# Tiles of fc1 inside the last attention units of a transformer block

### What is the reference?

```python
mod = silu(c) @ ada_w.T + ada_b          # shift, scale, gate for attention and for the MLP
h = modulate(rmsnorm(x, g1), scale_msa, shift_msa)
q, k, v = split(h @ qkv_w.T + qkv_b);  q, k = rmsnorm(q, qg), rmsnorm(k, kg)
o = softmax(q * 36**-0.5 @ k.T) @ v
x = x + tanh(gate_msa) * (o @ proj_w.T + proj_b)
h2 = modulate(rmsnorm(x, g2), scale_mlp, shift_mlp)
m = gelu(h2 @ fc1_w.T + fc1_b) @ fc2_w.T + fc2_b
x = x + tanh(gate_mlp) * m
```

### What was edited?

Both stages become one program block: `mlp_stage` returns its loads, tiles and engine programs, and the attention stage calls them. The fc1 tiles of pairs 0 to 3 of block 0 stand in and between the three slots without qkv and the last projection. The weights of pairs 2 to 8 are loaded to where the qkv weights lay, the first of them once the last qkv matmul is done. For this the rows of batches 0 and 1 are made ready one unit or more earlier, batch 1 through buffers of its own, and the weights of pairs 0 and 1 are split in batch 31. The rows of batches 2 and 3 are loaded after the last store of x1; batch 2 is squared, transposed and modulated at pairs 3, 4 and 5 of block 0 instead of 1, 3 and 4, batch 3 at 5, 6 and 7 instead of 4, 6 and 7.

```diff
@@ SyncE
             def batch(b, early):
+                if isinstance(b, int) and b == B - 1:
+                    sp.wait_ge(qkv_done, 4 * B)
+                    mlp.load_fc1_b(sp)
+                    for n in (2, 3):
+                        mlp.load_w1(sp, n)
                 if early == 2:
                     x1_out_of(b - 2)
...
             batch(B - 1, 2)
+            for n in (4, 5):
+                mlp.load_w1(sp, n)
             x1_out_of(B - 2)
             load_rows(B - 1)
+            mlp.load_w1(sp, 6)
+            mlp.store_g(sp, 0, 0)
+            for n in (7, 8):
+                mlp.load_w1(sp, n)
+            mlp.store_g(sp, 0, 1)
             x1_out_of(B - 1)
-            sp.wait_ge(x1_out, 16 * B)
+            mlp.sync(sp)
@@ TensorE, slot(b, g, early, parity, run)
+                if not run and g < 2:
+                    mlp.fc1_tile(pe, 0, g, 0)
                 if two:
                     scores(u)
+                if not run:
+                    mlp.fc1_tile(pe, 0, g, 1 if g < 2 else 0)
...
+                    if g == 3 and isinstance(b, int) and b == B - 1:
+                        second_transposed()
...
             slot(B, 2, 2, 0, run=False)
+            mlp.fc1_tile(pe, 0, 2, 1)
             o_transposed(B - 1)
+            mlp.fc1_tile(pe, 0, 3, 0)
             project(B - 1, 0, 14)
+            mlp.fc1_tile(pe, 0, 3, 1)
+            mlp.tensor(pe)
@@ ScalarE
+                if g == 3 and isinstance(b, int) and b == B - 1:
+                    act.wait_ge(x_t, B + 2)
+                    act.wait_ge(h_split, B + 1)
+                    for k in range(ACT_BLOCKS):
+                        modulate(B + 1, k)
+                    h_hi_of(B + 1, 1)
...
+                if isinstance(b, int) and b == B - 1:
+                    if g == 0:
+                        square_second()
+                    if g < EARLY:
+                        tile_hi(g)
...
             slot(B, 0, 2, 0, run=False)
+            mlp.w1_hi_of(act, 2)
             slot(B, 1, 2, 0, run=False)
+            mlp.w1_hi_of(act, 3)
+            for t in range(2):
+                mlp.gelu(act, 0, 0, t)
             slot(B, 2, 2, 0, run=False)
             ot_hi_of(B - 1)
-            for m in range(EARLY):
-                tile_hi(m)
+            for t in range(2):
+                mlp.gelu(act, 0, 1, t)
+            mlp.w1_hi_of(act, 4)
+            mlp.scalar(act)
@@ VectorE
+                if isinstance(b, int) and b == B - 1:
+                    if g == 1:
+                        guard_second()
+                    if g == 2:
+                        scale_second()
+                    if g < EARLY:
+                        tile_lo(g)
...
             slot(B, 0, 2, 0, run=False)
+            mlp.w1_lo_of(dve, 2)
             slot(B, 1, 2, 0, run=False)
+            mlp.w1_lo_of(dve, 3)
             slot(B, 2, 2, 0, run=False)
             ot_lo_of(B - 1)
-            h_lo_of(B + 1, 1)
-            for m in range(EARLY):
-                tile_lo(m)
+            for n in range(2):
+                mlp.g_sums(dve, 0, n)
+            mlp.w1_lo_of(dve, 4)
             gate_of(B - 1)
             last_x1()
+            mlp.vector(dve)
@@ fc1_tile: what a tile of block 0 waits for
+        if blk == 0 and t == 0:
             if n < EARLY:
+                pe.wait_ge(done.early_split, n + 1)
+                pe.wait_ge(done.qk_scaled, 4 * B - 1 + n)
+                pe.wait_ge(done.v_left, 4 * B - 1 + n)
+                pe.wait_ge(done.h_hi_made, B + 2)
             else:
+                pe.wait_ge(w1_split, n - EARLY + 1)
+            if n == 2:
+                pe.wait_ge(done.exp_done, 4 * HG * B)
+            if n == 3:
+                pe.wait_ge(gelu_done, 4)
@@ SyncE, the MLP's own program
+        sp.wait_ge(done.x1_out, 16 * B)
+        sp.wait_ge(done.x_t, B + 2)
+        sp.wait_ge(done.h_split, B + 2)
+        for b in (2, 3):
+            load_x(b)
@@ x_plan: square, transpose, modulate of batches 2 and 3
-            places = ((1, 3, 4), (4, 6, 7)) if blk == 0 else ...
+        steps = ((3, 4, 5), (5, 6, 7)) if blk == 0 else ...
```

More of the change, by code:

```diff
@@ L19 @@
 from contextlib import ExitStack
+from dataclasses import dataclass
 import concourse.bass as bass
@@ L89, in build, with mlp, w1, w2_front @@
         early_pairs = [w1_pair(nc, keep_sb, n) for n in range(EARLY)]
+        places = Places(next_at(), early_at, h2_at)
+        def mlp(done, x_rows, x_normed, x_scratch):
+            return mlp_stage(nc, whole, fc1_w, fc1_tail, fc1_bt, fc2_w, gate2_d, gb2_d, x1_d, x1g_d, g_d, out, coef,
+                             ident, minus_half, h2_hi, h2_lo, early_pairs, places, done, x_rows, x_normed, x_scratch)
         attention_stage(nc, x, cond_t, g1, g2, qkv_wt, qkv_b, qg, kg, proj_wt, proj_b, fc2_b, ada_wt, ada_b,
                         fc1_w, fc1_tail, gate1_d, gate2_d, gb2_d, x1_d, coef, ident, minus_half,
-                        h2_hi, h2_lo, early_pairs)
-        mlp_stage(nc, fc1_w, fc1_tail, fc1_bt, fc2_w, gate2_d, gb2_d, x1_d, x1g_d, g_d, out, coef, ident, minus_half,
-                  h2_hi, h2_lo, early_pairs, early_at, h2_at)
+                        h2_hi, h2_lo, early_pairs, places, mlp)
+@dataclass
+class Places:
+    base: int
+    early: int
+    h2: list
+    W1 = 9216
+    W2 = 16128
+    H = 20480
+    G = 7168
+    C = 7 * T * 4
+    ROWS = MP - EARLY
+    def w1(self, n):
+        return self.base + (n - EARLY) * self.W1
+    def w2_front(self, i):
+        return self.base + self.ROWS * self.W1 + i * self.W2
+    def g(self, i):
+        return self.w2_front(2) + i * self.G
+    def x(self, i):
+        return self.g(2) + i * DX * 4
+    def tail(self):
+        return self.x(3)
+    def small(self):
+        return self.tail() + self.C
+    def w2_back(self):
+        return self.small() + 160
+    def h(self, i):
+        return self.w2_back() + self.W2 + (1 - i) * self.H
+@dataclass
+class Handover:
+    qkv_done: object
+    qk_scaled: object
+    v_left: object
+    exp_done: object
+    h_hi_made: object
+    h_split: object
+    x_t: object
+    x1_out: object
+    gated_done: object
+    o_normed: object
+    early_split: object
+@dataclass
+class MlpPrograms:
+    load_w1: object
+    load_fc1_b: object
+    store_g: object
+    fc1_tile: object
+    w1_hi_of: object
+    gelu: object
+    w1_lo_of: object
+    g_sums: object
+    sync: object
+    tensor: object
+    scalar: object
+    vector: object
+    gpsimd: object
 def landing(nc, sb, name, shape):
@@ L487, in _, with second_transposed @@
             coef_part(1)
+            def second_transposed():
+                pe.wait_ge(second_scaled, 2)
+                pe.wait_ge(h_made, (B + 1) * KT)
+                for k in range(KT):
+                    last = nc.tensor.transpose(x_block(k), x_normed[:, k * P:(k + 1) * P], ident[:, :])
+                last.then_inc(x_t, 1)
             def x_transposed(b):
@@ L631, in slot @@
                     project(b - 2, 7, 14)
-                if g == 2:
+                if g == 2 and run:
                     x_transposed(b + 1)
@@ L962, in slot @@
                     ot_lo_of(b - 2)
-                if g == 1:
+                if g == 1 and run:
                     guard_x(b + 1)
@@ new lines, in sem, with at, landed_at @@
+    def sem(name):
+        return ctx.enter_context(nc.semaphore(name))
+    base, early_at, h0_at = places.base, places.early, places.h2
+    W2_BYTES, H_BYTES, G_BYTES, C_BYTES = places.W2, places.H, places.G, places.C
+    h_at = [places.h(i) for i in range(2)]
+    g_at, x_at, tail_at, small_at = places.g(0), places.x(0), places.tail(), places.small()
+    def at(name, shape, dt, offset):
+        return nc.alloc_sbuf_tensor_at(name, shape, dt, offset=offset)
+    def landed_at(name, shape, offset):
+        return at(name + "_raw", shape, F32, offset), at(name, shape, F32R, offset)
@@ new lines, in mlp_stage @@
+    x_flat = acc[:, 4:6, :].rearrange("p a b -> p (a b)")
+    squares = acc[:, 6:8, :].rearrange("p a b -> p (a b)")
+    PRODUCTS = ((0, 6), (5, 7), (4, 4), (1, 5), (2, 0), (6, 1), (3, 2))
+    P1, P6, P5, P7, P2, P3, P4 = (acc[:, bank, 0:NH] for _, bank in PRODUCTS)
+    b1_in = sem("b1_in")
+    w1_in = [sem(f"w1_landed{n}") for n in range(EARLY, MP)]
+    w1_hi_made = sem("w1_hi_made")
+    w1_split = sem("w1_split")
+    x_in = [sem(f"x1_landed{i}") for i in range(2)]
+    x_squared = sem("x1_squared")
@@ new lines, in mlp_stage @@
+    x_guarded = sem("x1_guarded")
+    x_rnorm = sem("x1_rnorm")
+    x_dup = sem("x1_dup")
+    x_scaled = sem("x1_scaled")
+    x_t = sem("x1_t")
+    h_made = sem("h2_made")
+    h_hi_made = sem("h2_hi_made")
+    h_split = sem("h2_split")
+    f_done = sem("f_done")
+    gelu_done = sem("gelu_done")
+    s_step = sem("s_step")
+    g_out = [sem(f"g_out{i}") for i in range(2)]
+    w2_in = [sem(f"w2_landed{k}") for k in range(MP)]
+    w2_sums = sem("w2_sums")
+    w2_hi_made = sem("w2_hi_made")
```

(294 more changed lines are left out.)

763 lines of the change are left out of this document (239 added, 524 removed).

### Where does the old version spend its time?

The page is one execution under the profiler, slowest core; times in us unless marked ns, Lnnn a source line. Parts: engine busy times, 40 slices in busy tenths (PEclk is TensorE's granted clock), DMA queues, the critical chain, the costliest instruction groups (busy, mean ns, idle before and its releaser), DMA issues.

```text
span 1739.7 us, 35691 instructions
## 1 busy us (share of the span) xinstructions
PE 1691.3 (97%) x11672; PEld 1545.1 (89%) x11672; DVE 1139.2 (65%) x2718; ACT 957.2 (55%) x2165; POOL 505.4 (29%) x740
## 2 busy tenths in 40 slices
PE   6999999999999999998799999999999999999998
PEld 3699999999999999997798888888888999999998
DVE  4788888888888888886542334423246766766675
ACT  4777777777777777776664435434434333333332
POOL 1355555565555565554001112111100000000000
PEclk8999999999999999998799999999999999999999
DMA  9501111111111111112546767666456676666665
GB/s 253 161 29 54 35 47 54 54 54 54 36 45 54 54 54 54 35 48 76 170 157 210 245 233 248 229 233 227 161 180 211 210 219 203 208 216 209 206 209 173
DMA packets 111149, 243.96 MB, mean 140 GB/s; under 512 B 12129, under 2 KB 26733, under 8 KB 111089
## 3 DMA queue, kind: packets, MB, share of 16 engines
q1 hardware_dynamic: 111088, 243.17, 43.4%
HBM read 157.97 MB, written 85.16 MB: 140 GB/s over the span
## 4 chain that ended last, share of the span: by engine, by line
PE 49%; DMA 1%; ACT 1%; DVE 1%; SPq 0%; issue 0%; ACTq 0%; DVEq 0%
PE acc L1445 25%; PE acc L1486 22%; PE acc L1429 1%; DMA gelu_sums<-g 0%; DMA w_lo_raw<-fc_w_dram 0%; DMA w_x_raw<-fc_tail_dram 0%; ACT g L1539 0%; ACT h L1510 0%; DVE w_lo L1628 0%; ACT w_hi L126 0%; DVE w_lo_raw L1623 0%; SPq L119 0%; DVE c L1679 0%; SPq L1329 0%; DVE c L1657 0%
## 5 line engine op out<-in xcount | busy, mean ns | idle before, releaser
L1097 POOL TENSOR_TENSOR rpow<-ssg,minus_half 128x8 f32<-128x8 f32 x128 | 222.5, 1739 | 314.0 <-DVE ssg L1002 314.0
L1486 PE MATMUL acc<-w_hi,a_hi 128*128 128x288 f32 x1008 | 299.6, 297 | 3.9 <-DVE a_lo L1650 3.8
L1486 PE MATMUL acc<-w_lo,a_hi 128*128 128x288 f32 x1008 | 296.5, 294 | 0.0
L1486 PE MATMUL acc<-w_hi,a_lo 128*128 128x288 f32 x1008 | 296.2, 294 | 0.0
L1550 ACT ACTIVATE a_hi<-a_lo_raw 128x896 fp32r<-128x896 f32 x144 | 137.1, 953 | 216.6 <-PE acc L1486 215.8
L1539 ACT ACTIVATE g<-acc,fc_b 128x512 f32<-128x512 f32 (+1 forms) x162 | 102.2, 638 | 236.3 <-PE acc L1445 230.4
L739 ACT ACTIVATE pr<-ts_ps,neg_max 128x128 f32<-128x128 f32 x512 | 145.4, 366 | 96.5 <-DVE neg_max L957 96.2
L1486 PEld LDWEIGHTS acc<-w_hi,a_hi 128*128 128x128 f32 x1008 | 189.4, 188 | 7.5 <-issue 4.4
L1486 PEld LDWEIGHTS acc<-w_lo,a_hi 128*128 128x128 f32 x1008 | 189.8, 188 | 0.0
L1486 PEld LDWEIGHTS acc<-w_hi,a_lo 128*128 128x128 f32 x1008 | 189.7, 188 | 0.0
L1637 DVE TENSOR_TENSOR g<-g 128x256 f32<-128x256 f32 (+1 forms) x81 | 31.9, 394 | 225.3 <-ACT g L1539 225.3
(11 more groups left out here) (184 smaller groups left out, 3830.6 us busy)
## 6 DMA issues: line engine op xcount, KB each, us to landing
a_lo_raw<-gelu_sums SPq DMA_DIRECT2D x144, 384.0 KB, 3.2
gelu_sums<-g SPq DMA_DIRECT2D x63, 768.0 KB, 3.9
xin<-x_dram SPq DMA_DIRECT2D x32, 288.0 KB, 2.9
xres<-x_dram SPq DMA_DIRECT2D x32, 288.0 KB, 3.1
gate<-gate_msa_rows SPq DMA_DIRECT2D x32, 288.0 KB, 4.0
x_after_attention<-x SPq DMA_DIRECT2D x32, 288.0 KB, 2.1
row<-x_after_attention SPq DMA_DIRECT2D x32, 288.0 KB, 4.5
bias<-gated_fc_bias_rows SPq DMA_DIRECT2D x32, 288.0 KB, 4.6
```

The source lines that it names most:

```text
L1097: nc.gpsimd.tensor_tensor(rpow[:, :], ssg[:, :], minus_half[:, :], ALU.pow).then_inc(qk_pow, 1)
L1486: ins = nc.tensor.matmul(acc[:, bank, 0:NH], a[:, s, :], w[:, s, :], start=(k == 0 and j == 0), stop=(k == MP - 1 and j == 2))
```

### How long did it take before?

| | |
|---|---|
| median of three runs | 1735.83 us |
| the profiled execution's own time / its span | 1742.17 / 1739.7 us |
| PE busy | 1691.3 us, 97% of the span |
| VectorE, ScalarE, GpSimd busy | 65%, 55%, 29% |
| mean granted TensorE clock | 0.987 |
| share of the chain that ended last: fc1 L1445, fc2 L1486 | 25%, 22% |

### What was predicted before the run?

The prediction took TensorE to bound the kernel, except between the last qkv pass and the second MLP block. There 31 us to win, less 19.5 us of losses, left about 12 us: 1724 us, between 1715 and 1732.

### Did it help?

Slower: a run takes 1.4% more time than it did.

The changed kernel takes 1761.16 us, the median of four runs (1758.22 to 1765.2), against 1738.37 us for the kernel before, the median of four runs beside it: a ratio of 1.0135 (95% interval 1.0114 to 1.0156). It is 1.35% slower where 0.7% faster was forecast.

A forecast was written before the change was run, and what follows sets the result against it.

The forecast's parts named there:

- Between the last qkv pass and the second block of fc1 there are 31 us of idle time and half clock to win: Last qkv pass to fc1's block 1: 74.3 us holding 43 us of work, so 31 us idle or at half clock.
- Batch 31 loses 3.5 us to added work: Batch 31: about 5 us more VectorE and 7 us more ScalarE work, VectorE already busy 17.38 of 20 us; 3.5 us lost.
- Eight us of waits for the splits of pairs 2 and 3 and for the gelu ahead of tile (3,0): After the last qkv pass: splits on VectorE ahead of pt_lo, and a gelu queued behind ot_hi, cost 8 us of waits.
- Four us for the rows of batch 2, four for half clock: Batch 2's rows, loaded after the last x1 store, cost 4 us of waiting; half clock behind the forecast waits costs 4 us.
- Nothing changes from the second block of fc1 (block 1) on: From fc1's block 1 to the end: the prediction's sum had no term, neither gain nor loss.
- The way to a slower end: From batch 31: ScalarE and VectorE limit, units await weight splits, half clock for 45 us; about 1745 us; slower by over 0.5%: 0.06.

### Why was the prediction wrong?

The measured outcome, 1.35% slower, has two causes of about equal size, both shown by taking them away alone. One is the place of h, the rows that fc1's matmuls stream: the change moved it to another address, and these matmuls then started 234 ns apart instead of 227. With h moved back to its old place modulo 2048 alone the kernel took 1745.19 instead of 1761.16 us, 14 us less by the ratios to the kernel before beside each. The other is the order of VectorE's program in the last attention units. With four of its weight splits one unit later, and nothing else changed, it took 1746.28 us, 11 us less by the ratios. Either one alone leaves it slower than before (ratios 1.0052 and 1.0071); both together, with an earlier row load, give 1729.89 us, ratio 0.9962.

- *Between the last qkv pass and the second block of fc1 there are 31 us of idle time and half clock to win.* The place was right: the stretch took 71.5 and 76.6 us in two executions of the old program and 67.2 to 70.1 in four of the changed one, in spite of new waits, and 62.1 with the splits later. From the first qkv pass of the last batch (31) to that block, the splits later brought 88.3 us, the earlier row load too 84.3, against 92.9 and 98.3 in the old program. That the idle time is 31 us was not tested.
- *Batch 31 loses 3.5 us to added work.* This step of the sum failed: it measured 13.4 us (35.09 against 21.71 us from its first to its last qkv pass). The forecast compared added work with VectorE's busy share. VectorE was idle: 6.93 and 4.87 us in front of two weight splits whose high parts ScalarE had not made yet, while pt_lo (the low part of the attention weights, which TensorE needs next) stood behind them. With the same work in another order TensorE's wait for pt_lo fell from 15.3 to 0.3 us, and batch 31 took 26.2 us, 4.5 more than before. So the price of the added work was about right; the price of its order was missing. The sum had this order for the weights of fc1's pairs 2 and 3, not for pairs 0 and 1 in batch 31.
- *Eight us of waits for the splits of pairs 2 and 3 and for the gelu ahead of tile (3,0).* About right: behind batch 31 two waits for pt_lo make 6.2 us (15.3 less the 9.1 in batch 31), and the gelu 1.6 us. A wait of 3.3 us for ScalarE's modulated rows of batch 1 stood in no term; it is still there, at 4.1 us, in the fastest version.
- *Four us for the rows of batch 2, four for half clock.* The wait was 7.0 us, 4.8 to 6.5 in four other runs with the late load, and the granted clock averaged 0.60 in the 5 us behind it. Loading the rows early left 2.4 us of it. No run prices the half clock by itself.
- *Nothing changes from the second block of fc1 (block 1) on.* The sum put this at nothing without a reason; it is the other step that failed, and it cost as much: 11.5 us in fc1 and 2.4 in fc2. The overlay of the weights on dead memory also moved h, and fc1's 512-column matmuls went from 227 to 234 ns apart. In the old program a shift of h by 32 bytes (g and x by 64) did the same and took 1749.11 us, against 1735.37 us beside it.
- *The way to a slower end:* VectorE and ScalarE become the limit, units wait for weight splits, and the clock stays at half, for 1745 us. Units did wait behind weight splits. But VectorE was busy at most 6.58 of 10 us where TensorE waited most, and the mean granted clock from batch 31 to block 1 was 0.87, against 0.84 and 0.89 in two executions of the old program.

Left open: whether h's own place counts or its distance from the weights (the run that moved both met neither of the old values), whether fewer bits than modulo 512 would do, and what makes the difference. The fc2 part was not isolated from the other tiles that moved along with h. The Trainium skill, "TensorE: Matmul & The Clock Gate", section "Back-to-back issue gap", gives a formula for the isolated gap at full clock that makes about 215.8 ns for 512 columns (an estimate, 512/2.4 + 2.5), and about 131 ns a matmul for a sustained stream with weight loads, neither with a term for an operand's place. This trace agrees with neither figure: 227 and 234 ns, by place alone.

### What carries over to other kernels?

When buffers move, compare the spacing of the unchanged matmuls ahead of any explanation by waits, and try the streamed operand at its old offset again, in low bits well beyond its alignment (here agreement modulo 512 was enough, modulo 64 was not). When work is hoisted into busy units, check each engine's program order: work that waits for another engine belongs behind what the bottleneck needs next. Busy shares say whether there is room, not whether an engine will stand still in front of the wrong instruction.

### What did the runs show of the hardware?

The rate of these streams of fp32r matmuls depends on where the streamed operand lies. The start of h modulo 512, the start of the fc1 weights modulo 512 and the median spacing of starts, for 512 columns and for the 256 of block 1:

| kernel | h | weights | 512 columns | 256 columns |
|---|---|---|---|---|
| before | 416 | 160 | 227 ns | 120 ns |
| h moved back, modulo 2048 / modulo 512 | 416 | 160 | 227 ns | 120 ns |
| the change | 64 | 160 | 234 ns | 117 ns |
| the change, h 32 bytes on | 96 | 160 | 233 ns | 113 ns |
| before, h 32 bytes on, g and x 64 | 448 | 160 | 234 ns | 117 ns |
| the change, weights 32 and h 64 bytes on | 128 | 192 | 233 ns | 114 ns |

What is the best place for 512 columns is the worst of these for 256. With h at 416 the median spacing for 512 columns is 227 ns at every position of a tile; at 64 the medians run from 231 to 238 ns. Rows four and six have the same distance of h from the weights, 448 modulo 512, and medians within 1 ns of each other. That fits the distance as what counts but doesn't show it: row five, at another distance, lies within 1 ns of them for 512 columns too. The granted clock was 1.00 in all these streams.
